# Eight-core decoder layer: quantiser multipliers from the held largest value alone, the bias b1 as one f32 row, the squares summed later, and tile 3's stacks issued ahead of the row loads

## The chip, the cores and the metric

The kernel runs on all 8 cores of one Trainium2 chip. Each core works on its own eight sequences, with nothing exchanged between cores. The metric is the device time of one launch in microseconds (us), which is that of the slowest core; lower is better.

## The reference

The input `x` is (64, 64, 256), a context `c` has the same shape. Three blocks follow, each added to its input and normalised over the 256 channels:

```python
x = layernorm(x + attn(x))          # masked so that every row averages its whole sequence: mean, Wv, Wo, bo
x = layernorm(x + xattn(x, c))      # 8 heads of 8 channels, attention over the 256 channel positions, rotary
x = layernorm(x + ffn(x))

def bitlinear158(x, w, b):          # w: sign-like values -1, 0, 1 times mean|w|
    r = x * rsqrt(mean(x*x) + 1e-5)                 # rms_norm
    s = 127 / clip(max|r|, 1e-5)
    return (clip(round(r*s), -128, 127) / s) @ weight_quant(w).T + b
def ffn(x):
    h = gelu(silu(bitlinear158(x, w1, b1)))         # 256 -> 1024
    h = layer_norm(h) * ln_g + ln_b
    return bitlinear158(h, w2, b2)                  # 1024 -> 256
```

The multiplier of a quantised row is `127/max|r|` times the reciprocal root mean square of that row. As `max|r|` is `max|x|` times the same reciprocal, that reciprocal cancels in the product `r*s`, except where the clip holds. It does not cancel in the scale that the result is multiplied with afterwards.

## The kernel before, in words

A core holds 512 tokens as four tiles (0 to 3) of 128 tokens on the 128 partitions. All is written by hand as five instruction streams, one per engine, which meet at semaphores: SP issues every DMA, in one queue and in program order; POOL does the powers (`pow` with -0.5), splits and small columns; ACT does the exponentials and the other functions; PE (TensorE) the matmuls; DVE (VectorE) the rest. On each engine the order of the calls at the end of its block is the order of work.

**Attention.** For each tile, q and k are made, split into a high and a low f16 part, and copied by DMA into "stacks" of four bands of rows (`stack_part`, L290-296: four DMAs for `k_stack`, four for `q_stack` of a tile). `attention(t)` on PE waits for both stacks of its tile, then `score_set` (L713) writes scores, ACT takes `exp` (L500, 32 of them, eight a tile), `weigh` (L730) multiplies with v. Between the sets, `fill` places steps of the tile before: `turn_o` (L743), `turn_back` (L750), `project_out` (L755). DVE's `second_sum` (L1148 and the rows behind) and `second_norm` (L1162 to L1182) make the tokens of a tile, their largest value, the multiplier `mul2`, the quantised row block `xq`, the result's scale `scale1` and its reciprocal `u_col`.

**b1.** The bias is added inside the matmul, divided by the scale: `up(t)` (L793, L795) first multiplies a column block of `u` with rows of b1, then adds two f16 matmuls, for each of two halves of 512 columns. To do it in bf16 with the precision of f32, b1 is split on POOL into three bf16 parts (`split_b1`), which nine DMAs bring into nine rows (L310), and `u` likewise (`split_u`, five POOL instructions for a tile, L359 and L363); `turn_tokens(t)` (L777, L778) transposes `xq` and multiplies the nine columns of `u` with an identity, `keep_tokens(t)` (L1188, L1190) takes them out of PSUM. SP sends the nine rows, then b2, ln_g and ln_b spread over the partitions (L311 to L313), all between the stacks of tile 2 and those of tile 3.

**Feed-forward.** For each tile ACT does `silu` (L524), `gelu` (L529), `sum_deviations` (L535, a Square with the sum read out), later `sum_squares` (L542) over the normalised row, `quantise_hidden` for tile 2 (L557), and `keep_hidden` (L550), which takes the transposed quantised rows out of PSUM in halves. DVE does `centre_hidden` (L1197), `hidden_norm` (L1205, and the largest value, L1208), `hidden_scales` (L1216 to L1223), `quantise_hidden` for tiles 0, 1 and 3 (L1230), and at the end `third_sum` (L1243), statistics and `third_norm` (L1257). `hidden_scales` waits for POOL's reciprocal root mean square `rmsh`, and this for `sum_squares` of the tile. PE's `turn_hidden` (L808) transposes, `down` (L822) multiplies with w2. Calls of `warm_up` (L630) are matmuls whose result nobody reads.

The calls on PE behind the attention of tile 3:

```python
up(0); weigh(15); turn_tokens(1); turn_o(3); up(1); turn_back(3); project_out(3)
warm_up(2); turn_tokens(2); warm_up(2); up(2); wait y2_made 4, silu_made 2
warm_up(5); turn_tokens(3); warm_up(1); up(3); warm_up(4); turn_hidden(0); down(0)
warm_up(5); turn_hidden(1); turn_hidden(2); down(1); turn_hidden(3); down(2); down(3)
```

Of the kernel before, what the change touches and what calls it, by code (L numbers as in the profile page):

```python
# [28 lines left out]
P = 128  # L29
BATCH, SEQ, DIM = 64, 64, 256  # L30
TILES = BATCH * SEQ // P // CORES
# [16 lines left out]
PARTS = 3  # L48
# [10 lines left out]
def build(nc, x, ctx_in, attn_w, qk_w, rope, vo_w, bo_attn, w1t, w2t, b1, ln_g, ln_b, b2, out):  # L59
    with ExitStack() as stack:  # L60
# [9 lines left out]
        def per_tile(name, shape, dt=F32):  # L70
# [38 lines left out]
        w_step, w_inv, w_step127 = sb("w_step", [P, 2]), sb("w_inv", [P, 2]), sb("w_step127", [P, 2])  # L109
# [32 lines left out]
        u_t = per_tile("u_t", [PARTS * PARTS, P], BF16)  # L142
# [16 lines left out]
        top2, lim2, inv2, mul2, scale1, u_col = (  # L159
            sb(n, [P, TILES]) for n in ("top2", "lim2", "inv2", "mul2", "scale1", "u_col"))  # L160
        sumh, mean_h, neg_mean, devh = (sb(n, [P, TILES]) for n in ("sumh", "mean_h", "neg_mean", "devh"))
        sumsq, msh, rmsh, toph, limh, invh, mulh, scale2 = (
            sb(n, [P, TILES]) for n in ("sumsq", "msh", "rmsh", "toph", "limh", "invh", "mulh", "scale2"))
# [20 lines left out]
        limh_held = sem("limh_held")  # L184
        act_gq_made, last_gq_t_kept = sem("act_gq_made"), sem("last_gq_t_kept")
        b1_split, b1_spread, u_split, eye_b16_made = (sem(n) for n in ("b1_split", "b1_spread", "u_split", "eye_b16_made"))
# [31 lines left out]
        squared, msh_made, rmsh_made, limh_made, invh_made, mulh_made, gq_made = (  # L218
            sem(n) for n in ("squared", "msh_made", "rmsh_made", "limh_made", "invh_made", "mulh_made", "gq_made"))
# [52 lines left out]
        def _(sp):  # L272
# [24 lines left out]
            for t in range(TILES):  # L297
                stack_part(k_parts, 0, k_high, t, K_PART, k_stack[t], k_stacked)
                stack_part(k_parts, 1, k_low, t, K_PART, k_stack[t], k_stacked)
                if t == 1:  # L300

                    sp.dma_start(w_raw[:, 1, :], w2t).then_inc(w_loaded[1], 16)
                    sp.dma_start(b1_s[:, :], b1).then_inc(b1_loaded, 16)
                stack_part(q_parts, 0, q_high, t, Q_PART, q_stack[t], q_stacked)
                stack_part(q_parts, 1, q_low, t, Q_PART, q_stack[t], q_stacked)
                if t == 2:
                    for row in range(PARTS * PARTS):
                        if row == 0:
                            sp.wait_ge(b1_split, 2 * PARTS - 1)
                        sp.dma_start(b1_rows[row:row + 1, :], b1_parts[:, row % PARTS, :]).then_inc(b1_spread, 16)  # L310
                    sp.dma_start(b2_s[:, :], b2.partition_broadcast(P)).then_inc(b2_loaded, 16)  # L311
                    sp.dma_start(ln_g_s[:, :], ln_g.partition_broadcast(P)).then_inc(ln_g_loaded, 16)
                    sp.dma_start(ln_b_s[:, :], ln_b.partition_broadcast(P)).then_inc(ln_b_loaded, 16)  # L313
# [8 lines left out]
        def _(pool):  # L322
# [30 lines left out]
            def split_bf16(whole, parts, left, made, before):  # L353

                for n in range(PARTS):
                    rest = whole if n == 0 else left[n - 1]
                    if n > 0:
                        pool.wait_ge(made, before + 2 * n)
                    nc.gpsimd.tensor_scalar(parts[n], rest.to_broadcast(list(parts[n].shape)), 1.0, 0.0, ALU.mult,  # L359
                                            ALU.add).then_inc(made, 1)  # L360
                    if n < PARTS - 1:
                        pool.wait_ge(made, before + 2 * n + 1)
                        nc.gpsimd.tensor_tensor(left[n], rest, parts[n][:, 0:rest.shape[1]],  # L363
                                                ALU.subtract).then_inc(made, 1)

            def split_b1():
                pool.wait_ge(b1_loaded, 16)
                split_bf16(b1_s[:, :], [b1_parts[:, n, :] for n in range(PARTS)],
                           [b1_left[:, n, :] for n in range(PARTS - 1)], b1_split, 0)

            def split_u(t):

                pool.wait_ge(u_made, t + 1)
                split_bf16(u_col[:, t:t + 1], [u_parts[t][:, n, :] for n in range(PARTS)],
                           [u_left[:, t, n:n + 1] for n in range(PARTS - 1)], u_split, (2 * PARTS - 1) * t)

# [35 lines left out]
            def round_weights(i, part):  # L412

                raw = w_raw[:, i, INNER * part:INNER * part + INNER]
                pool.wait_ge(step_made, 3)
                nc.gpsimd.tensor_scalar(raw, raw, w_inv[:, i:i + 1], ROUND32, ALU.mult, ALU.add).then_inc(w_round, 1)  # L416
# [17 lines left out]
            nc.gpsimd.tensor_scalar(eye_b16[:, :], eye_s, 1.0, 0.0, ALU.mult, ALU.add).then_inc(eye_b16_made, 1)  # L434
# [7 lines left out]
            split_b1()  # L442
# [5 lines left out]
            for t in range(TILES):  # L448
                power2(t)
                if t == TILES - 1:  # L450
# [989 lines left out]
```

## Time and profile before

| | us |
|---|---|
| median of 3 runs | 117.97 (117.96 to 119.62) |
| the profiled execution, its own time | 118.43 |
| its span on the slowest core (core 0) | 116.7 |
| spans of the eight cores | 116.7, 112.3, 109.4, 113.0, 115.7, 111.2, 108.5, 112.6 |
| busy on core 0: PE, DVE, ACT, POOL | 84.5, 72.1, 72.9, 53.3 |

The span is from the first to the last instruction of a core; the execution's own time is 1.73 us more. All times in the rows are counted from the start of the core's span. A row of a timeline gives start, duration, engine, line, operation, output and inputs, count, and in brackets how long the engine had been idle and what ended that. The share of busy time says little here, since no engine is busy throughout; what counts is the stretch at whose end each engine waits.

### The profile page before, as it was taken

What the parts mean: (1) busy time and instruction counts of PE and PEld (TensorE: products, weight loads), DVE (VectorE), ACT (ScalarE), POOL (GpSimd) and SP (SyncE); (2) the same over time, 40 slices, a digit from 0 to 9 for tenths busy, and PEclk for the clock granted to TensorE, in tenths of its full rate; (3) what the DMA queues carried; (4) which work ended last, traced back from release to release, by engine and by line L of the source; (5) the groups of instructions that cost most, each with busy time, mean ns of one, the idle gap of its engine ahead of it and who ended that gap; (6) DMA issues with size and microseconds to landing.
All of it is one profiled execution on the core that took longest, in us unless ns stands there. A gap on an engine that the chain in (4) does not pass through costs nothing. (4 is left out here: it accounts for less than half of the span.)

```text
span 116.7 us, 2118 instructions; the slowest of 8 cores (108.5 to 116.7 us)
## 1 busy us (share of the span) xinstructions
PE 84.5 (72%) x704; PEld 53.5 (46%) x704; DVE 72.1 (62%) x216; ACT 72.9 (62%) x110; POOL 53.3 (46%) x110
## 2 busy tenths in 40 slices
PE   4959999986699789797059999987739320588800
PEld 4956898862244454443024533543525210476500
DVE  1010759779959612497205695287959786999880
ACT  5001127859489989979037389649991999769200
POOL 8602269634685395028200074017687238840340
PEclk9996799999679999999855589999996785559975
DMA  3999933239332121048900000000000000000022
GB/s 67 157 202 276 324 146 98 60 93 303 108 99 65 46 28 11 17 149 122 277 20 6 0 0 0 6 0 3 0 0 0 0 0 0 0 0 0 6 89 97
DMA packets 8654, 8.39 MB, mean 72 GB/s; under 512 B 2241, under 2 KB 7362, under 8 KB 8386
## 3 DMA queue, kind: packets, MB, share of 16 engines
q1 hardware_dynamic: 8642, 8.23, 26.7%
q8 instruction: 7, 0.11, 0.4%
q14 instruction: 5, 0.04, 0.2%
HBM read 5.59 MB, written 0.52 MB: 52 GB/s over the span
## 5 line engine op out<-in xcount | busy, mean ns | idle before, releaser
L500 ACT ACTIVATE probs<-score 128x1024 f32<-128x1024 f32 x32 | 31.3, 1039 | 10.4 <-PE score L713 10.3
L730 PE MATMUL pv<-probs,v_cols 128*32 128x256 f32 x256 | 19.7, 431 | 2.3 <-ACT probs L500 1.6
L630 PE MATMUL score<-ones_mean 128*128 128x128 f32 x54 | 11.8, 381 | 1.5 <-DVE mean_block L1268 1.5
L630 PEld LDWEIGHTS score<-ones_mean 128*128 128x128 f32 x54 | 10.9, 288 | 2.6 <-DVE mean_block L1268 1.5
L730 PEld LDWEIGHTS pv<-probs,v_cols 128*32 128x32 f32 x256 | 7.4, 118 | 10.2 <-issue 4.0
L713 PE MATMUL score<-q_stack,k_stack 32*128 32x256 f16 x128 | 7.4, 305 | 5.0 <-DMA q_stack<-q_parts 4.5
L399 POOL TENSOR_TENSOR rstd<-var,minus_half 128x1 f32<-128x1 f32 x8 | 4.6, 572 | 10.3 <-DVE var L1015 10.3
L359 POOL TENSOR_SCALAR u_parts<-u_col 128x3 bf16<-128x3 f32 x4 | 1.1, 285 | 17.8 <-DVE u_col L1179 17.8
L822 PE MATMUL misc<-ternary,shared 128*128 128x256 f16 x16 | 2.9, 345 | 5.4 <-ACT shared L550 5.4
L713 PEld LDWEIGHTS score<-q_stack,k_stack 32*128 32x128 f16 x128 | 2.2, 95 | 9.5 <-DMA k_stack<-k_parts 4.9
L403 POOL TENSOR_TENSOR rstd<-var,minus_half 128x2 f32<-128x2 f32 x4 | 2.8, 704 | 7.5 <-DVE var L1156 7.5
L524 ACT ACTIVATE w_raw<-score,scale 128x1024 f32<-128x1024 f32 x4 | 4.5, 1118 | 2.6 <-PE score L795 2.6
L333 POOL TENSOR_TENSOR x_s<-x_s,bo_attn_s 128x256 f32<-128x256 f32 x4 | 3.0, 782 | 5.7 <-ACT bo_attn_s L567 4.9
L743 PE MATMUL misc<-vo_w_s,o_raw 128*128 128x72 f32 x32 | 5.3, 317 | 0.5 <-DVE y L1148 0.3
L1205 DVE SCALAR_TENSOR_TENSOR w_raw<-hz,rstdh,ln_b_s 128x1024 f32<-128x1024 f32 x4 | 5.1, 1277 | 0.7 <-POOL rstdh L399 0.7
L743 PEld LDWEIGHTS misc<-vo_w_s,o_raw 128*128 128x128 f32 x32 | 4.7, 225 | 1.7 <-ACT o_raw L506 0.8
L1197 DVE SCALAR_TENSOR_TENSOR hz<-w_raw,mean_h,ln_g_s 128x1024 f32<-128x1024 f32 x4 | 5.0, 1282 | 0.6 <-POOL mean_h L381 0.6
L795 PE MATMUL score<-ternary,xq_t 128*128 128x512 f16 x16 | 5.3, 414 | 0.0
L480 ACT COPY v_cols<-score 128x128 f32<-128x128 f32 x8 | 1.8, 280 | 5.6 <-PE score L679 5.6
L1188 DVE TENSOR_SCALAR xq_t<-misc 128x256 f16<-128x256 f16 x2 | 0.6, 292 | 7.4 <-PE misc L778 7.4
L416 POOL TENSOR_SCALAR w_raw<-w_raw,w_inv 128x1024 f32<-128x1024 f32 x4 | 4.4, 1125 | 1.4 <-DVE w_step L1123 1.4
L1208 DVE TENSOR_REDUCE toph<-w_raw 128x1 f32<-128x1024 f32 x4 | 4.9, 1220 | 0.1
(170 smaller groups left out, 211.3 us busy)
## 6 DMA issues: line engine op xcount, KB each, us to landing
w_raw<-w1t SPq DMA_DIRECT2D x1, 1024.0 KB, 10.9
k_stack<-k_parts SPq DMA_DIRECT2D x16, 64.0 KB, 1.9
q_stack<-q_parts SPq DMA_DIRECT2D x16, 64.0 KB, 2.1
w_raw<-w2t SPq DMA_DIRECT2D x1, 1024.0 KB, 5.9
attn_w_s<-attn_w SPq DMA_DIRECT2D x2, 256.0 KB, 5.1
ln_g_s<-ln_g SPq DMA_DIRECT2D x1, 512.0 KB, 7.5
ln_b_s<-ln_b SPq DMA_DIRECT2D x1, 512.0 KB, 8.9
out<-x SPq DMA_DIRECT2D x4, 128.0 KB, 2.5
```

Of the source, the lines that this page charges most:

```text
L399: nc.gpsimd.tensor_tensor(rstd[:, t:t + 1], var[:, t:t + 1], minus_half[:, :], ALU.pow).then_inc(done, 1)
L416: nc.gpsimd.tensor_scalar(raw, raw, w_inv[:, i:i + 1], ROUND32, ALU.mult, ALU.add).then_inc(w_round, 1)
L500: nc.scalar.activation(probs[n % RING][:, :, :], score[n % SCORE_PAIRS][:, :, :], ACT.Exp, scale=SCALE).then_inc(exped, 1)
L524: nc.scalar.activation(hidden[t], pair[:, :, :].rearrange("p a n -> p (a n)"), ACT.Silu, scale=scale1[:, t:t + 1]).then_inc(silu_made, 1)
L630: nc.tensor.matmul(bank[:, 0:P], ones_mean[:, :], ones_mean[:, :], start=True, stop=True)
L713: last = nc.tensor.matmul(bank, k_stack[t][rows, j, keys], q_stack[t][rows, j, :], start=True, stop=True)
L730: last = nc.tensor.matmul(pv[ROWS * i:ROWS * i + ROWS, j // 2, :], v_cols[t][:, half, QUAD * j + i, :], weights, start=(half == 0 and j % ...
L743: last = nc.tensor.matmul(misc[:, at:at + PAIRS // 2 * V_COLS], o_raw[b][:, P * half:P * half + P], used_rows, start=True, stop=True)
L795: last = nc.tensor.matmul(pair[:, half, :], xq_t[t][:, m, :], w1q[:, m, columns], start=False, stop=(m == 1))
L1197: nc.vector.scalar_tensor_tensor(hz[t % 2][:, :], hidden[t], mean_h[:, t:t + 1], ln_g_s[:, :], ALU.subtract, ALU.mult).then_inc(hz_made, 1)
L1205: nc.vector.scalar_tensor_tensor(hy[t], hz[t % 2][:, :], rstdh[:, t:t + 1], ln_b_s[:, :], ALU.mult, ALU.add).then_inc(hy_made, 1)
L1208: nc.vector.tensor_reduce(toph[:, t:t + 1], hy[t], AX.X, ALU.max, apply_absolute_value=True).then_inc(toph_made, 1)
```

## The change

`second_norm` and the new `hidden_multiplier` make the multiplier as the reciprocal of the held largest value over 127, with no use of the reciprocal root mean square; `scale1` and, in the new `hidden_scale`, `scale2` take it in afterwards. `LEAST_TOP` is the least value that is held. So `sum_squares` is needed only for `scale2`, and ACT's four calls of it stand later, between the calls of `keep_both`. b1 is one f32 row of 1024 on one partition, loaded by one DMA; `u` is one column, transposed in f32, and `up` multiplies the two in f32. `split_b1`, `split_u`, the nine row DMAs and the bf16 identity are gone. SP sends b2, ln_g and ln_b behind the stacks of tile 3. PE has two waits for `silu` more (`turn_hidden(1)`, `down(1)`), DVE's `keep_tokens(3)` stands between `centre_hidden(0)` and `centre_hidden(1)`, POOL's `add_b2(3)` behind `hidden_power(1)`.

```diff
@@ SP
                 stack_part(q_parts, 1, q_low, t, Q_PART, q_stack[t], q_stacked)
-                if t == 2:
-                    for row in range(PARTS * PARTS):
-                        if row == 0:
-                            sp.wait_ge(b1_split, 2 * PARTS - 1)
-                        sp.dma_start(b1_rows[row:row + 1, :], b1_parts[:, row % PARTS, :]).then_inc(b1_spread, 16)
-                    sp.dma_start(b2_s[:, :], b2.partition_broadcast(P)).then_inc(b2_loaded, 16)
...
+            sp.dma_start(b2_s[:, :], b2.partition_broadcast(P)).then_inc(b2_loaded, 16)
...
@@ POOL
             for t in range(TILES):
                 power2(t)
...
-                split_u(t)
...
-            mean_square_power(0)
...
+            for t in range(TILES):
                 mean_square_power(t)
@@ PE, turn_tokens and up
-                pe.wait_ge(u_split, (2 * PARTS - 1) * (t + 1))
+                pe.wait_ge(u_made, t + 1)
...
-                nc.tensor.matmul(bank[0:PARTS * PARTS, 2 * P:3 * P], u_parts[t][:, :, :].rearrange("p a b -> p (a b)"),
-                                 eye_b16[:, :], start=True, stop=True).then_inc(xq_turned, 1)
+                nc.tensor.transpose(bank[0:1, 2 * P:3 * P], u_col[:, t:t + 1], eye_s).then_inc(xq_turned, 1)
...
-                    nc.tensor.matmul(pair[:, half, :], u_t[t][:, :], b1_rows[:, columns], start=True, stop=False)
+                    nc.tensor.matmul(pair[:, half, :], u_t[t][:, :], b1_row[:, columns], start=True, stop=False)
@@ PE, turn_hidden and down
+                if t == 1:
+                    pe.wait_ge(silu_made, 3)
...
+                if t == 1:
+                    pe.wait_ge(silu_made, TILES)
@@ DVE, second_norm
-                nc.vector.reciprocal(inv2[:, now], lim2[:, now]).then_inc(inv2_made, 1)
...
+                nc.vector.reciprocal(mul2[:, now], lim2[:, now]).then_inc(mul2_made, 1)
...
+                nc.vector.tensor_scalar(scale1[:, now], lim2[:, now], rstd2[:, t, 1:2], w_step[:, 0:1], ALU.mult,
                                         ALU.mult).then_inc(scale1_made, 1)
@@ DVE, in the place of hidden_scales
+            def hidden_multiplier(t):
+                now = slice(t, t + 1)
+                dve.wait_ge(toph_made, t + 1)
+                nc.vector.tensor_scalar(limh[:, now], toph[:, now], 1.0 / 127.0, LEAST_TOP / 127.0, ALU.mult,
+                                        ALU.max).then_inc(limh_made, 1)
+                dve.wait_ge(limh_made, t + 1)
+                nc.vector.reciprocal(mulh[:, now], limh[:, now]).then_inc(mulh_made, 1)
+
+            def hidden_scale(t):
+                dve.wait_ge(rmsh_made, t + 1)
+                dve.wait_ge(limh_made, t + 1)
+                nc.vector.tensor_scalar(scale2[:, t:t + 1], limh[:, t:t + 1], rmsh[:, t:t + 1], w_step[:, 1:2], ALU.mult,
+                                        ALU.mult).then_inc(scale2_made, 1)
@@ DVE, the order of the calls
             centre_hidden(0)
+            keep_tokens(last)
             centre_hidden(1)
-            keep_tokens(last)
             hidden_norm(0)
+            hidden_multiplier(0)
+            quantise_hidden(0)
             hidden_norm(1)
-            hidden_scales(0, 1)
-            quantise_hidden(0)
+            hidden_multiplier(1)
+            quantise_hidden(1)
             centre_hidden(2)
             centre_hidden(3)
             hidden_norm(2)
+            hidden_multiplier(2)
             hidden_norm(3)
-            hidden_scales(1, 2)
-            quantise_hidden(1)
-            hidden_scales(3, 1)
+            hidden_multiplier(3)
             quantise_hidden(3)
+            hidden_scale(0)
             third_sum(0)
```

The first place is SP's queue, from the q stacks of tile 1 to those of tile 3. Before:

```order
L295 DMA q_stack<-q_parts 32x4x256 x4
L295 DMA k_stack<-k_parts 32x4x256 x4
L295 DMA q_stack<-q_parts 32x4x256 x4
L310 DMA b_rows<-b_parts 1x128x8 x9
L311 DMA b_s<-b 128x256
L312 DMA ln_g_s<-ln_g 128x1024
L313 DMA ln_b_s<-ln_b 128x1024
L295 DMA k_stack<-k_parts 32x4x256 x4
L295 DMA q_stack<-q_parts 32x4x256 x4
```

After:

```order
L285 DMA q_stack<-q_parts 32x4x256 x4
L285 DMA k_stack<-k_parts 32x4x256 x4
L285 DMA q_stack<-q_parts 32x4x256 x4
L285 DMA k_stack<-k_parts 32x4x256 x4
L285 DMA q_stack<-q_parts 32x4x256 x4
L296 DMA b_s<-b 128x256
L297 DMA ln_g_s<-ln_g 128x1024
L298 DMA ln_b_s<-ln_b 128x1024
```

Line L295 is L285 now. The eight issues of tile 3 come directly behind those of tile 2; the nine issues of `b_rows` are gone, and b2 (`b_s`), ln_g and ln_b follow the last stack.

The second place is ACT, from `sum_deviations` of tiles 2 and 3 (`abs_dump,devh`) to its last instruction. Before:

```order
L535 ACTIVATE abs_dump,devh<-w_raw,neg_mean 128x1024 x2
L542 ACTIVATE abs_dump,sumsq<-w_raw 128x1024
L550 ACTIVATE shared<-pv,minus_round 128x512
L550 ACTIVATE shared<-score,minus_round 128x512
L542 ACTIVATE abs_dump,sumsq<-w_raw 128x1024 x2
L557 ACTIVATE shared<-w_raw,plus_round,mulh 128x1024
L550 ACTIVATE shared<-score,minus_round 128x512 x2
L550 ACTIVATE shared<-pv,minus_round 128x512
L550 ACTIVATE shared<-score,minus_round 128x512 x2
```

After:

```order
L491 ACTIVATE abs_dump,devh<-w_raw,neg_mean 128x1024 x2
L506 ACTIVATE shared<-pv,minus_round 128x512
L506 ACTIVATE shared<-score,minus_round 128x512
L498 ACTIVATE abs_dump,sumsq<-w_raw 128x1024
L506 ACTIVATE shared<-score,minus_round 128x512 x2
L498 ACTIVATE abs_dump,sumsq<-w_raw 128x1024
L513 ACTIVATE shared<-w_raw,plus_round,mulh 128x1024
L498 ACTIVATE abs_dump,sumsq<-w_raw 128x1024
L506 ACTIVATE shared<-pv,minus_round 128x512
L506 ACTIVATE shared<-score,minus_round 128x512
L498 ACTIVATE abs_dump,sumsq<-w_raw 128x1024
L506 ACTIVATE shared<-score,minus_round 128x512
```

L542 is L498 now (`abs_dump,sumsq`, the squares), L550 is L506 (`keep_hidden`), L557 is L513 (`quantise_hidden` of tile 2). The square pass of tile 0, which stood ahead of the gelus, comes behind `keep_both(0)`; that of tile 1 now stands behind `keep_both(1)`, and `keep_both(1)` ahead of tile 2's quantisation.

## Rows read from the trace of the kernel before

**Rows 1.** Cores, span and mean granted clock:

```profile
core 0: 116.7 us, clock 0.849
...
core 3: 113.0 us, clock 0.874
...
core 6: 108.5 us, clock 0.888
```

**Rows 2.** Issues of SP's queue, core 0: start us, us, engine, line, what, count:

```profile
40.25 6.88 SPq L310 DMA_DIRECT2D b_rows<-b_parts  x9
...
49.41 3.99 SPq L295 DMA_DIRECT2D k_stack<-k_parts  x4
53.45 2.61 SPq L295 DMA_DIRECT2D q_stack<-q_parts  x4
```

**Rows 3.** Timeline of core 0, around tile 3 of the attention:

```profile
48.27 0.48 DVE L1148 SCALAR_TENSOR_TENSOR y<-misc,bo_col,tokens 128x256 f32<-128x256 f32 x1 [3.63 <-PE misc L755]
...
59.52 0.62 PE L713 MATMUL score<-q_stack,k_stack 32*128 32x256 f16 x8 [4.47 <-DMA q_stack<-q_parts]
...
71.88 1.28 ACT L597 ACT_TABLE_LOAD   x1
```

**Rows 4.** Timeline of core 6, the same two marks:

```profile
47.45 0.48 DVE L1148 SCALAR_TENSOR_TENSOR y<-misc,bo_col,tokens 128x256 f32<-128x256 f32 x1 [3.63 <-PE misc L755]
...
63.74 1.28 ACT L597 ACT_TABLE_LOAD   x1
```

**Rows 5.** Timelines of DVE and ACT, core 3:

```profile
49.49 0.48 DVE L1148 SCALAR_TENSOR_TENSOR y<-misc,bo_col,tokens 128x256 f32<-128x256 f32 x1 [3.64 <-PE misc L755]
...
66.81 1.28 ACT L597 ACT_TABLE_LOAD   x1
...
85.66 1.11 ACT L524 ACTIVATE w_raw<-score,scale 128x1024 f32<-128x1024 f32 x1 [3.44 <-PE score L795]
```

**Rows 6.** Timeline of PE, core 0, f32 matmuls of 256 columns back to back:

```profile
14.11 1.03 PE L672 MATMUL score<-ctx_s,qk_w_s 128*128 128x256 f32 x4
14.98 1.03 PE L686 MATMUL misc<-tokens,qk_w_s 128*128 128x256 f32 x4
```

**Rows 7.** Timeline of PE, core 6, tile 0's and 2's first FFN matmul and what follows:

```profile
63.02 0.39 PE L793 MATMUL score<-b_rows,u_t 9*128 9x512 bf16 x1
63.34 0.60 PE L795 MATMUL score<-ternary,xq_t 128*128 128x512 f16 x2
...
72.77 0.39 PE L793 MATMUL score<-b_rows,u_t 9*128 9x512 bf16 x1 [0.31 <-DVE u_t L1190]
...
74.38 1.28 PE L630 MATMUL score<-ones_mean 128*128 128x128 f32 x10
78.25 0.27 PE L777 MATMUL misc<-eye,xq 128*128 128x128 f16 x2 [2.59 <-POOL u_parts L359]
```

**Rows 8.** Timeline of core 6, feed-forward part to the last tile:

```profile
81.15 1.11 ACT L524 ACTIVATE w_raw<-score,scale 128x1024 f32<-128x1024 f32 x1 [2.00 <-PE score L795]
...
90.42 0.67 ACT L550 ACTIVATE shared<-pv,minus_round 128x512 f16<-128x512 f16 x1
...
91.56 1.05 ACT L542 ACTIVATE abs_dump<-w_raw 128x1024 f32<-128x1024 f32 x1
...
91.72 1.89 PE L822 MATMUL misc<-ternary,shared 128*128 128x256 f16 x8 [5.13 <-ACT shared L550]
...
93.40 1.79 PE L630 MATMUL score<-ones_mean 128*128 128x128 f32 x10
...
102.28 0.47 DVE L1243 SCALAR_TENSOR_TENSOR y<-score,scale,tokens 128x256 f32<-128x256 f32 x1
```

**Rows 9.** DMA issues of the page, section 6, core 0: KB each, us from issue to landing:

```profile
ln_b_s<-ln_b SPq DMA_DIRECT2D x1, 512.0 KB, 8.9
```

**Rows 10.** Costliest groups of the page, section 5, core 0:

```profile
L1205 DVE SCALAR_TENSOR_TENSOR w_raw<-hz,rstdh,ln_b_s 128x1024 f32<-128x1024 f32 x4 | 5.1, 1277 | 0.7 <-POOL rstdh L399 0.7
...
L1197 DVE SCALAR_TENSOR_TENSOR hz<-w_raw,mean_h,ln_g_s 128x1024 f32<-128x1024 f32 x4 | 5.0, 1282 | 0.6 <-POOL mean_h L381 0.6
...
L1208 DVE TENSOR_REDUCE toph<-w_raw 128x1 f32<-128x1024 f32 x4 | 4.9, 1220 | 0.1
```

More of the change, by code:

```diff
@@ L47 @@
 EPS = 1e-5
-PARTS = 3
+LEAST_TOP = float(1e-5 * np.sqrt(EPS))
 QUANTISED_BY_ACT = 2
@@ L158, in build @@
         var2, rstd2 = sb("var2", [P, TILES, 3]), sb("rstd2", [P, TILES, 2])
-        top2, lim2, inv2, mul2, scale1, u_col = (
-            sb(n, [P, TILES]) for n in ("top2", "lim2", "inv2", "mul2", "scale1", "u_col"))
+        top2, lim2, mul2, scale1, u_col = (
+            sb(n, [P, TILES]) for n in ("top2", "lim2", "mul2", "scale1", "u_col"))
         sumh, mean_h, neg_mean, devh = (sb(n, [P, TILES]) for n in ("sumh", "mean_h", "neg_mean", "devh"))
-        sumsq, msh, rmsh, toph, limh, invh, mulh, scale2 = (
-            sb(n, [P, TILES]) for n in ("sumsq", "msh", "rmsh", "toph", "limh", "invh", "mulh", "scale2"))
+        sumsq, msh, rmsh, toph, limh, mulh, scale2 = (
+            sb(n, [P, TILES]) for n in ("sumsq", "msh", "rmsh", "toph", "limh", "mulh", "scale2"))
         score = [stack.enter_context(nc.psum_tensor(f"score{i}", [P, 2, 512], F32)) for i in range(SCORE_PAIRS)]
@@ L351, in split_q @@
                                         ALU.subtract).then_inc(q_low, 1)
[L353 to L375, printed above, removed]
             def hidden_mean(t):
@@ L449, in _ @@
                 power2(t)
-                if t == TILES - 1:
-                    hidden_mean(0)
-                    hidden_mean(1)
-                split_u(t)
-                if t == TILES - 1:
-                    hidden_power(0)
-                    hidden_power(1)
-                add_b2(t)
-            mean_square_power(0)
-            hidden_mean(2)
-            hidden_mean(3)
-            hidden_power(2)
-            hidden_power(3)
-            for t in range(1, TILES):
+                if t < TILES - 1:
+                    add_b2(t)
+            for t in (0, 1):
+                hidden_mean(t)
+            for t in (0, 1):
+                hidden_power(t)
+            add_b2(TILES - 1)
+            for t in (2, 3):
+                hidden_mean(t)
+            for t in (2, 3):
+                hidden_power(t)
+            for t in range(TILES):
                 mean_square_power(t)
@@ L533, in sum_deviations, with sum_squares @@
                 after(act, deviated, t)
-                after(act, squared, t // 2)
                 nc.scalar.activation(abs_dump[:, :], hidden[t], ACT.Square, bias=neg_mean[:, t:t + 1],
                                      accum_out=devh[:, t:t + 1]).then_inc(deviated, 1)
-            def sum_squares(t, sums_before):
+            def sum_squares(t):
                 after(act, hy_made, t + 1)
                 after(act, squared, t)
-                after(act, deviated, sums_before)
+                act.wait_ge(deviated, TILES)
                 nc.scalar.activation(abs_dump[:, :], hy[t], ACT.Square,
@@ L607, in _ @@
             silu(3)
-            sum_squares(0, 2)
             gelu(2)
@@ L612, in _ @@
             sum_deviations(3)
-            sum_squares(1, 4)
             keep_both(0)
-            sum_squares(2, 4)
-            sum_squares(3, 4)
+            sum_squares(0)
+            keep_both(1)
+            sum_squares(1)
             quantise_hidden(QUANTISED_BY_ACT)
-            keep_both(1)
+            sum_squares(2)
             keep_both(2)
+            sum_squares(3)
             keep_hidden(3, 0)
@@ L787, in up @@
                     pe.wait_ge(w_quant, 2)
[L788 removed]
+                    pe.wait_ge(b1_loaded, 16)
                 if t == 3:
@@ L1183, in second_norm @@
                                         ALU.add).then_inc(xq_made, 1)
+                dve.wait_ge(scale1_made, t + 1)
+                nc.vector.reciprocal(u_col[:, now], scale1[:, now]).then_inc(u_made, 1)
             def keep_tokens(t):
@@ L1350, in _ @@
             keep_last_hidden()
+            hidden_scale(1)
             third_sum(1)
@@ L1354, in _ @@
             third_variance(1)
+            hidden_scale(2)
             third_sum(2)
             third_stats(2)
+            hidden_scale(3)
             third_sum(3)
```

63 lines of the change are left out of this document (15 added, 48 removed).

## The prediction

> **What bounds the kernel now.** I read the spans of the cores first. They differ by 8.2 us: core 0 takes 116.7, core 3 113.0, core 6 108.5 [rows 1], and the time is that of the slowest. So the question is first what core 0 does that core 6 does not. I compare them between two marks: the start of `second_sum(0)` on DVE (in tile 2's attention) and the start of ACT's table load behind the last exponential, which I call E. Core 0 goes from 48.27 to 71.88, that is 23.61 us [rows 3]; core 6 from 47.45 to 63.74, 16.29 us [rows 4]; core 3 from 49.49 to 66.81, 17.32 us [rows 5]. The cause on core 0 stands in PE's timeline: before tile 3's scores PE idles 4.47 us until the DMA of `q_stack` has landed [rows 3], and works slowly for some us afterwards, so the 4.47 become 7.32. On SP the stacks of tile 3 are issued at 49.41 and 53.45, the latter until 56.06, behind 6.88 us of issues for the b1 rows and behind the loads of ln_g and ln_b [rows 2], of which ln_b alone takes 8.9 us to land [rows 9]. The scores start 3.5 us after the last issue.
>
> From E to the end of the span core 6 takes 44.8, core 0 44.8 and core 3 46.2 us [rows 1, 3 to 5]. This is one chain through PE, ACT and DVE, without a DMA until the store. Here the reader is to see who releases whom: PE's `turn_tokens(3)` waits 2.59 us for POOL's split of u [rows 7], `silu(3)` waits 2.00 us on core 6 and 3.44 us on core 3 for `up(3)` [rows 5, 8], and the first `down` waits 5.13 us for ACT [rows 8].
>
> **The stacks of tile 3.** Their eight issues move ahead of nine row issues (removed) and three loads. On core 0 the place is free at 40.25, and eight issues take about 5.3 (2.61 for four), so they are out at 45.6, some 10 us before now; the scores need them at 55.05 (59.52 less the wait). Nothing large is queued ahead of them. I take the stall as gone on every core. The loads that come behind them lose at most a few us, as the row issues are gone too: ln_g is first read at E+11.3, some 18 us later. b2 comes out at about 46, before POOL's first use behind tile 0's multiplier. Each core then takes core 6's 16.29 us between the marks: core 0 reaches E at 64.6, core 3 at 65.8. Of the three shown core 3 is now last, because it starts later, not because it waits; what the loads at the start cost it is not touched by the change. Credit on E of the slowest core: 71.88 - 65.78 = 6.1 us, which the other cores' lateness has already cut from 7.3.
>
> **The b1 row in f32.** Two f32 matmuls of 256 columns take 0.87 us from start to start (14.11 to 14.98, [rows 6]), so 512 columns take 0.87. The bf16 one of 512 columns takes 0.32 from its start to the next (63.02 to 63.34, [rows 7]). The difference is 0.55 for a half; with the load of an f32 weight I take 0.6, so 1.2 for an `up`, 4.8 for four. Bounds: 0 if one row were as cheap as nine bf16 rows, and 2.4 for each `up` if PE ran it at half clock. I stay at 1.2, the price of the nearest row, which is the same operation at full clock.
>
> What hides it? PE works in one order. `up(0)` stands ahead of `weigh(15)`, whose output ACT, PE and DVE pass on to `turn_o(3)`; `up(1)` stands ahead of `turn_back(3)`. So the last tile's tokens come 2.4 us later: `up(2)`, at E+9.03 (72.77), goes to E+11.43. Now `turn_tokens(3)` waits for POOL's split. That goes, as `u_col` is used directly. What is late next is PE itself: `up(2)` and five warm-ups take 2.89 us (72.77 to 74.38+1.28), with the f32 rows 4.09, so `turn_tokens(3)` starts at E+15.5, against E+14.5 now [rows 7]. From there to `silu(3)` it is 2.90 now (78.25 to 81.15) [rows 7, 8], 4.1 with the last pair of f32 rows: E+19.6, against E+17.4 on core 6. Of 4.8 us, 2.2 remain behind the removed wait.
>
> On core 3 `silu(3)` starts at E+18.85 now, 1.44 later than on core 6 [rows 5], since PE had idled for the split there and `up(3)` ran at half clock. With the idle gone I take `up(3)` at full clock on all cores, so core 3 gets 1.4 us back. The Trainium skill, "TensorE: Matmul & The Clock Gate", Part 1, has the throttled clock as the default and activity as what releases it; by that the credit follows, and the slowest core's span would be 112.9 as below. If the clock followed the amount of work instead, the credit would be missing and the span would be 114.3.
>
> **The squares.** `keep_both(0)` comes 9.27 us after `silu(3)` now (81.15 to 90.42) with two square passes in between, of 1.15 and 1.05 us to the next start; without them it is 7.05, so E+26.7, just as now [rows 8]. What was to be won by moving them is eaten by the f32 rows. Then `down(0)` and five warm-ups: 91.72 to 93.40+1.79 is 3.5 us on core 6, up to 4.0 with all at half clock, and as PE stands idle before it as long as now, they stay slow. In PE's order they end at E+31.5 to 32.0. Now the new order on ACT bites: `keep_both(1)` stands ahead of the quantisation of tile 2 and needs `turn_hidden(1)`, which PE has queued behind those warm-ups. Before, ACT did two square passes and then the quantisation in that time. So ACT waits some 3 us behind `sum_squares(0)`, and from E+32.0 to 32.5 has: `keep_both(1)` 1.15, squares 1.1, quantisation 1.15, squares 1.1, `keep_both(2)` 1.15, squares 1.1, the half of tile 3 0.7, together 7.4 (a pass of 1024 columns to the next start 1.14 to 1.15 [rows 8], the halves likewise). That gives E+39.4 to 39.9, then `down(3)` about 1.15, so the last `third_sum` starts at E+40.6 to 41.1, against E+38.54 now (102.28) [rows 8]. That is 2.0 to 2.5 later, and I take 2.3.
>
> **DVE.** Its order is now tile by tile. From `keep_tokens(3)` at E+16.0 it has four of each of `centre` 1.28, `norm` 1.28 and largest value 1.22 [rows 10], less one `centre`, three quantisations of about 0.85, and multipliers of about 0.4 where four small steps cost 0.8. That is 3 x 1.28 + 4 x 2.5 + 2.55 + 1.1 = 17.5, so tile 3's quantisation starts at E+33.5, no later than ACT wants it. It does not bind. The three or four `hidden_scale` of about 0.15 lie in DVE's waits for `down`. `second_norm` loses one step of 0.2 for each tile, which lies in the waits that PE's queue decides. The splits of b1 and the two waits for `silu` cost nothing, as their events are many us past.
>
> **The sum.** The slowest core: E at 65.8, then core 6's 44.8 plus 2.3, together 112.9, against 116.7: 3.8 us less. In the profiled execution's own time that is 118.43 - 3.8 = 114.6; the median is 0.46 below that execution, so 114.2.
>
> **Rivals.**
> 1. *The f32 rows are nearly free.* For it: the matmul has only one row of data. Against it: the records of f32 matmuls here have the same step whatever they hold, 0.22 us for 256 columns. Then `silu(3)` comes about 4.2 earlier than in my chain, all behind it likewise, and the span is 108.7: 110.0 us.
> 2. *The stacks are late all the same*, that is, the DMA engines and not the queue's order hold them up on core 0. Against it: on core 6 the same order left no wait. Then core 0 keeps E at 71.88 and gets the 2.3 on top, 120.3 us.
> 3. *PE's clock falls in the longer stretch.* Slower than before: if the `up` calls run at half clock, each takes 2 x 2.97 = 5.9 where I count 2.97. One such `up` on the path gives 117.2, two give 120.2 and three 123.1; it decides from the second on. For it: PE's clock was low on core 0 after its stall. Against it: no stall is left there, and PE waits under 1 us at any place between E and `up(3)`.
> 4. *The start decides.* The cores come to the first mark up to 2 us apart here, and by chance another core is later in the timed runs; and the stall there is shorter than on core 0. Then the gain is about half, 116.2 us.
>
> **How the numbers follow.** Forecast 0.62; rival 1 0.08; rival 2 0.05; rival 3 0.05; rival 4 0.20. About 2% (2.4 us, below 115.6 or above 120.3) is what a measurement of this kernel can tell from no change. The forecast with its own bounds (0.55 to 0.65 for a half, clock credit or none) lies between 113 and 115.7, so nearly all of it and rival 1 count as faster, with a little of rival 4: 0.71. Rival 3 and part of rival 2 are slower: 0.07. The rest, 0.22, is the same. The range 111.8 to 117.3 leaves out most of rivals 1, 2 and 3.
>
> **What would show it.** Right: no idle of PE before tile 3's scores on any core; 16.3 us between the marks; b1's f32 matmul with 0.85 to 0.95 from its start to the next; `turn_tokens(3)` directly behind the warm-ups; ACT idle some 3 us before `keep_both(1)`; slowest core at about 113, one that starts late. Wrong: a wait for a stack of tile 3, or for ln_g or b2; a step of under 0.5 us for the f32 row; half clock in `up(0)` to `up(2)`; a last `third_sum` before E+39 or after E+42; DVE without a gap from `keep_tokens(3)` to the end.

## The result and the profile after

| | us |
|---|---|
| kernel before, median of 4 runs | 117.97 (117.91 to 119.62) |
| changed kernel, median of 4 runs | 123.19 (120.75 to 127.84) |
| ratio of the comparable runs | 1.024 (1.021 to 1.027): slower |
| profiled execution of the changed kernel | 120.75, span 119.0 (core 3) |

The runs at 125.61 and 127.84 were disturbed executions, which lie over 1.5% above the fastest or have one die behind the other at a lower clock: they are in the median but not in the ratio, and everything below is compared by the undisturbed executions (120.75 and 120.77 us for the changed kernel, 117.9 to 118.0 for the one before). Forecast were 114.2 us and, in the profiled execution, a span of 112.9. So the forecast fails by 6.1 us of span, and in sign.

Cores of the changed kernel, against [rows 1]:

```profile
core 3: 119.0 us, clock 0.840
...
core 5: 116.7 us, clock 0.897
```

The cores now lie within 2.3 us of each other where they were 8.2 us apart, and all are late. SP's queue on core 3, against [rows 2]:

```profile
38.19 2.47 SPq L285 DMA_DIRECT2D k_stack<-k_parts  x4
40.70 2.49 SPq L285 DMA_DIRECT2D q_stack<-q_parts  x4
```

Timeline of core 3, the two marks and silu(3), against [rows 3 to 5]:

```profile
47.43 0.48 DVE L1105 SCALAR_TENSOR_TENSOR y<-misc,bo_col,tokens 128x256 f32<-128x256 f32 x1 [3.64 <-PE misc L711]
...
63.68 1.28 ACT L553 ACT_TABLE_LOAD   x1
...
89.53 1.12 ACT L481 ACTIVATE w_raw<-score,scale 128x1024 f32<-128x1024 f32 x1 [6.25 <-PE score L749]
```

Up to E all is as forecast: the stacks are out at 43.2, PE waits for a stack of tile 3 on no core, and between the marks stand 16.25 us (forecast 16.29). E is at 63.68; on the slowest core by this mark (core 5) it is at 65.10. Everything is lost behind it. `silu(3)` comes at E+25.85 where E+19.6 was forecast, and from there to the end of the span it is 29.5 instead of 27.5. PE's timeline on core 3, against [rows 7]; L747 is the f32 row, L749 the f16 part, L586 the warm-ups:

```profile
62.96 1.12 PE L747 MATMUL score<-b_row,u_t 1*128 1x512 f32 x2
64.01 0.60 PE L749 MATMUL score<-ternary,xq_t 128*128 128x512 f16 x2
...
66.14 1.07 PE L686 MATMUL pv<-probs,v_cols 128*32 128x256 f32 x16
...
68.74 1.12 PE L747 MATMUL score<-b_row,u_t 1*128 1x512 f32 x2
69.80 0.60 PE L749 MATMUL score<-ternary,xq_t 128*128 128x512 f16 x2
70.33 1.73 PE L747 MATMUL score<-b_row,u_t 1*128 1x512 f32 x2
71.99 1.04 PE L749 MATMUL score<-ternary,xq_t 128*128 128x512 f16 x2
...
83.49 2.07 PE L747 MATMUL score<-b_row,u_t 1*128 1x512 f32 x2
85.50 1.03 PE L749 MATMUL score<-ternary,xq_t 128*128 128x512 f16 x2
```

Windows of core 3 (busy time of PE, PEld, DVE, ACT, POOL, then PE's granted clock):

```profile
66.00:69.00 3.00, 2.83 (x29) 1.80 (x29) 0.63 (x3) 1.39 (x2) 0.00 (x0) 1.00 0.03 5
69.00:71.00 2.00, 2.00 (x5) 0.44 (x5) 1.86 (x8) 0.00 (x0) 0.00 (x0) 0.93 0.00 0
71.00:73.00 2.00, 2.00 (x5) 0.54 (x4) 0.33 (x2) 0.00 (x0) 0.72 (x1) 0.50 0.00 0
...
79.00:81.00 2.00, 2.00 (x9) 1.05 (x9) 1.74 (x5) 1.89 (x5) 1.32 (x2) 0.99 0.02 4
81.00:83.00 2.00, 2.00 (x13) 1.94 (x11) 0.04 (x1) 1.99 (x2) 1.83 (x4) 0.50 0.00 0
...
86.00:90.00 4.00, 4.00 (x10) 1.67 (x9) 3.86 (x7) 0.47 (x1) 0.00 (x0) 0.50 0.00 0
```

Read the two views together. The f32 row takes 1.05 us to the next start (62.96 to 64.01), not 0.87. And in the second half of `up(1)` the same operation needs 1.66 (70.33 to 71.99), in `up(3)` 2.01: the granted clock has gone from 1.00 (2.4 GHz) to 0.50 (1.2 GHz), while PE was busy for 2.00 of 2.00 us and had idled for no more than 0.17 us since `up(0)`. It comes back by 79 and falls again behind 81, again with PE busy throughout. This is the outcome of rival 3, the clock at half in `up` calls, but not by way of idle time.

It is so on all cores: in this trace and in that of the repeat further down, every one of the eight cores has stretches of half clock between `up(0)` and the end of `up(3)`. They do not begin at the same call everywhere: in `up(0)` on core 4, in the second half of `up(1)` on core 3, and only in the second half of `up(2)` on core 2.

### The profile page after: what moved, and what is told of

The parts are those of the page before. It is cut to its first block and busy times, and to the rows that moved or that the text cites. A ratio compares the mean times of both kernels' runs of the same rounds, so it can differ in the third digit from the quotient of the medians.

```text
span 119.0 us, 2091 instructions; the slowest of 8 cores (116.7 to 119.0 us)
## 1 busy us (share of the span) xinstructions
PE 91.9 (77%) x712; PEld 57.0 (48%) x712; DVE 71.9 (60%) x208; ACT 72.6 (61%) x110; POOL 43.8 (37%) x84
## 5 line engine op out<-in xcount | busy, mean ns | idle before, releaser
L686 PE MATMUL pv<-probs,v_cols 128*32 128x256 f32 x256 | 18.0, 400 | 2.8 <-ACT probs L457 1.9
L586 PE MATMUL score<-ones_mean 128*128 128x128 f32 x54 | 12.5, 398 | 1.5 <-DVE mean_block L1221 1.5
L586 PEld LDWEIGHTS score<-ones_mean 128*128 128x128 f32 x54 | 11.7, 305 | 2.6 <-DVE mean_block L1221 1.5
L747 PE MATMUL score<-b_row,u_t 1*128 1x512 f32 x16 | 11.5, 807 | 0.3
L371 POOL TENSOR_TENSOR tokens<-tokens,b_s 128x256 f32<-128x256 f32 x4 | 3.3, 835 | 11.9 <-DVE xq L1133 11.9
L669 PE MATMUL score<-q_stack,k_stack 32*128 32x256 f16 x128 | 6.6, 272 | 0.6 <-issue 0.6
L1105 DVE SCALAR_TENSOR_TENSOR y<-misc,bo_col,tokens 128x256 f32<-128x256 f32 x4 | 1.9, 481 | 7.5 <-PE misc L711 7.5
L749 PE MATMUL score<-ternary,xq_t 128*128 128x512 f16 x16 | 6.1, 473 | 0.0
L340 POOL TENSOR_SCALAR neg_mean<-sumh 128x1 f32<-128x1 f32 x4 | 1.2, 310 | 11.3 <-ACT w_raw L486 11.3
L506 ACT ACTIVATE shared<-score,minus_round 128x512 f16<-128x512 f16 x5 | 3.3, 685 | 3.2 <-PE score L764 3.2
L642 PE MATMUL misc<-tokens,qk_w_s 128*128 128x256 f32 x16 | 5.2, 453 | 0.0
L780 PEld LDWEIGHTS misc<-ternary,shared 128*128 128x128 f16 x16 | 1.8, 120 | 6.7 <-ACT shared L506 6.3
L699 PE MATMUL misc<-vo_w_s,o_raw 128*128 128x72 f32 x32 | 4.4, 280 | 0.7 <-DVE y L1105 0.3
```

What stands on the lines that cost most here:

```text
L586: nc.tensor.matmul(bank[:, 0:P], ones_mean[:, :], ones_mean[:, :], start=True, stop=True)
L642: last = nc.tensor.matmul(misc[:, DIM * i:DIM * i + DIM], w, tokens[t][:, :], start=True, stop=True)
L669: last = nc.tensor.matmul(bank, k_stack[t][rows, j, keys], q_stack[t][rows, j, :], start=True, stop=True)
L686: last = nc.tensor.matmul(pv[ROWS * i:ROWS * i + ROWS, j // 2, :], v_cols[t][:, half, QUAD * j + i, :], weights, start=(half == 0 and j % ...
L747: nc.tensor.matmul(pair[:, half, :], u_t[t][:, :], b1_row[:, columns], start=True, stop=False)
L749: last = nc.tensor.matmul(pair[:, half, :], xq_t[t][:, m, :], w1q[:, m, columns], start=False, stop=(m == 1))
```

## The experiments

Times are medians. The experiments ran in three series, each on a chip of its own, with the kernel before run seven times in each. That kernel scatters (114.62 to 119.5, 115.91 to 121.86 and 118.23 to 125.1), and in its trace PE waits for the stacks on seven of the eight cores, for 0.79 to 5.07 us. So I compare the experiments mainly with each other. The first series holds the stacks alone, both kernels that follow it and the 128 rows; the second the 32 rows, the order, the warm-ups and both edits with bf16; the third the repeats and both edits with 128 rows. In the diffs only the lines that matter stand; "..." marks a cut.

**The stacks alone.** The kernel before with SP's loads behind the last stack, all else as it was:

```diff
-                if t == 2:
-                    for row in range(PARTS * PARTS):
...
+            sp.dma_start(b2_s[:, :], b2.partition_broadcast(P)).then_inc(b2_loaded, 16)
+            sp.wait_ge(b1_split, 2 * PARTS - 1)
+            for row in range(PARTS * PARTS):
+                sp.dma_start(b1_rows[row:row + 1, :], b1_parts[:, row % PARTS, :]).then_inc(b1_spread, 16)
```

> The kernel before with one edit: b2, the nine b1 rows, ln_g and ln_b are issued behind tile 3's stacks. Theory (the stacks' wait was worth what the forecast gave it, and the loss comes from b1 in f32): no idle of PE before tile 3's scores, 16.3 us between the two marks on every core, slowest span about 112 us, time about 113.5 us (ratio 0.96). Rival (the wait only hid another one, or the nine row issues behind the stacks make up(0) wait): over 116 us.

113.88 us (113.09 to 114.58), span 112.7 on core 1:

```profile
65.83 0.38 PE L791 MATMUL score<-b_rows,u_t 9*128 9x512 bf16 x1
...
67.54 1.07 PE L728 MATMUL pv<-probs,v_cols 128*32 128x256 f32 x16
...
85.39 1.11 ACT L522 ACTIVATE w_raw<-score,scale 128x1024 f32<-128x1024 f32 x1 [3.43 <-PE score L793]
```

No core waits for a stack. E is at 66.55 on core 1, so `silu(3)` comes at E+18.84. An `up` with bf16 rows takes 1.71 us (65.83 to 67.54). Against the 117.9 of the result's series this part wins 4.1 us, about as forecast, and in the third series, on one chip, 4.3 to 5.2 (113.93 against 118.23 and 119.12). The first series alone would not show it: its one comparable run of the kernel before took 114.62.

**Stacks and the f32 row.** The same, plus b1 as one f32 row, without the splits and the nine row loads; multipliers and squares as before. Of the edit, the line in `up`:

```diff
...
-                    nc.tensor.matmul(pair[:, half, :], u_t[t][:, :], b1_rows[:, columns], start=True, stop=False)
+                    nc.tensor.matmul(pair[:, half, :], u_t[t][:, :], b1_row[:, columns], start=True, stop=False)
```

> The edit of the stacks and b1 as one f32 row, without the new multipliers and squares. Theory (the f32 row costs both 1.05 us where it was 0.32 and the half clock that PE falls to in the second up): slower than the run with the stacks alone by 5 to 7 us, about 119.5 us, with granted clock 0.5 in parts of up(1) to up(3). Rival (the new order of squares and warm-ups on ACT and PE is the main loss): slower than the stacks alone by 3 us or less, about 116 us.

122.03 and 121.06 us (two more runs reach 124.41): 7.7 above the stacks alone, more than the 5 to 7 that were expected. The trace is of a run at 123.91. Core 7, the slowest (span 122.0), has half clock through the whole of `up(2)`, 2.01 us for a step of the f32 row:

```profile
81.90 2.07 PE L753 MATMUL score<-b_row,u_t 1*128 1x512 f32 x2
83.91 1.03 PE L755 MATMUL score<-ternary,xq_t 128*128 128x512 f16 x2
84.87 2.07 PE L753 MATMUL score<-b_row,u_t 1*128 1x512 f32 x2
```

**All but the f32 row.** The changed kernel with b1 and u in bf16 parts again, splits and row loads included. Of the edit, the line in `up`:

```diff
...
-                    nc.tensor.matmul(pair[:, half, :], u_t[t][:, :], b1_row[:, columns], start=True, stop=False)
+                    nc.tensor.matmul(pair[:, half, :], u_t[t][:, :], b1_rows[:, columns], start=True, stop=False)
```

> The changed kernel with b1 in bf16 parts as before (split on POOL, nine rows), all else of the change kept. Theory (f32 is the loss): about 113.5 us, as quick as the stacks alone within 1.5 us, clock 1.0 up to silu(2). Rival (the order on ACT and PE is the loss): 117 us or more.

114.52 us (113.81 to 114.69, one more at 115.65), 0.6 above the stacks alone, with ranges that overlap. So the new multipliers, the later squares and the new order win nothing, and the loss lies in the f32 row.

The clock did not stay at 1.00 up to `silu(2)`, as was expected: with bf16 rows too some cores fall behind `up(2)`. The same code with two edits in the part behind (both edits with bf16, below) shows it on its core 7, where PE had idled 0.46, 0.50 and 0.27 us since `up(1)`:

```profile
75.00:77.00 2.00, 2.00 (x9) 1.68 (x9) 0.95 (x6) 0.37 (x2) 0.64 (x4) 0.55 0.00 0
```

It costs nothing there: `silu(2)` starts 16.6 to 16.7 us behind E on all cores of both kernels.

**The f32 row with 128 rows.** What of it costs: the length of the steps, or the clock? `b1_row` and `u_t` get 128 rows, of which 127 are zeros, so the sum is the same while the matmul reads 128 rows. It adds five memsets on POOL:

```diff
-        b1_row = sb("b1_row", [1, INNER])
+        b1_row = sb("b1_row", [P, INNER])
...
-        u_t = per_tile("u_t", [1, P])
+        u_t = per_tile("u_t", [P, P])
```

> The changed kernel, but the f32 matmul of b1 has 128 rows on both sides, of which 127 hold zeros: the same columns in the same type, with the array's rows in use. Adds five memsets on POOL. Theory (PE's clock falls since a matmul of one row counts for little, though PE is busy without a gap): granted clock 1.0 throughout up(0) to up(2), silu(3) at most 21.5 us after the table load E, slowest span about 114 us, time about 115.5 us. Rival (f32 columns or the load of all cores pull the clock down): clock 0.5 in up(1) or up(2) as in the changed kernel, time about 120.7 us. The step of the f32 matmul: 1.05 us if it belongs to f32 with 512 columns, 0.87 us if it is due to the single row.

115.18 us (114.57 to 115.55), 5.6 below the changed kernel. Core 5, the slowest, span 113.5:

```profile
64.91 1.12 PE L752 MATMUL score<-b_row,u_t 128*128 128x512 f32 x2
65.87 0.59 PE L754 MATMUL score<-ternary,xq_t 128*128 128x512 f16 x2
66.30 1.02 PE L752 MATMUL score<-b_row,u_t 128*128 128x512 f32 x2
...
67.68 1.07 PE L691 MATMUL pv<-probs,v_cols 128*32 128x256 f32 x16
...
84.27 1.11 ACT L486 ACTIVATE w_raw<-score,scale 128x1024 f32<-128x1024 f32 x1 [1.25 <-PE score L754]
```

and its windows:

```profile
66.00:69.00 3.00, 3.00 (x26) 1.15 (x23) 0.56 (x4) 1.29 (x3) 0.70 (x1) 1.00 0.00 0
69.00:71.00 2.00, 1.83 (x11) 1.29 (x11) 1.05 (x4) 1.21 (x2) 0.00 (x0) 1.00 0.03 8
71.00:73.00 2.00, 2.00 (x9) 0.96 (x7) 1.77 (x8) 0.00 (x0) 0.12 (x1) 1.00 0.00 0
```

PE is no busier than in the changed kernel, and before `up(2)` it even waits 1.16 us, but the clock stays at 1.00 in every window from 63 to 83, on all eight cores. With E at 65.62, `silu(3)` is at E+18.65, and it is E+18.64 to 18.66 on all eight. The step of the f32 row is neither of the two that were expected (1.05 or 0.87): it is 0.96 in the first half (64.91 to 65.87) and 0.86 in the second (66.30 to 67.16).

**The f32 row with 32 rows.** The same with 32 rows, 31 of them zeros, for `b1_row` and `u_t` (the memsets stay):

```diff
...
-        b1_row = sb("b1_row", [P, INNER])
+        b1_row = sb("b1_row", [32, INNER])
```

> As the run with 128 rows, but with 32 rows on both sides of b1's f32 matmul, 31 of them zeros. Theory (the clock falls for want of rows in use, by degrees): with a quarter of the rows the clock either holds (time about 115.2 us, as with 128) or falls in some cores as in the changed kernel (over 118 us); the run tells which, no side is forecast. Rival (only the special case of a single row matters): 115.2 us and clock 1.0 through up(2).

119.49 us, and four more runs up to 121.9: between the two. It is not the chip: on the same one the two kernels with 128 rows that follow took 113.3 and 114.0. The trace is of a run at 120.02; its core 7 (span 118.2):

```profile
73.18 1.62 PE L752 MATMUL score<-b_row,u_t 32*128 32x512 f32 x2
```

```profile
69.00:72.00 3.00, 2.83 (x29) 1.82 (x29) 0.78 (x3) 1.39 (x2) 0.00 (x0) 1.00 0.02 5
72.00:75.00 3.00, 3.00 (x7) 0.53 (x6) 2.04 (x9) 0.00 (x0) 0.72 (x1) 0.78 0.00 0
75.00:78.00 3.00, 2.54 (x8) 1.63 (x7) 0.09 (x1) 1.76 (x3) 0.00 (x0) 0.50 0.00 0
```

On cores 2, 3 and 7 the fall sits in the second half of `up(1)`, as on core 3 of the changed kernel; core 1 falls later, at about 81 us, and cores 0, 4, 5 and 6 keep 1.00 from 61 to 87. As the memsets are the same as with 128 rows, they are not what holds the clock there. That some cores fall and others don't is seen in this one trace. `silu(3)` of the profiled executions, from E on, sorts the kernels:

| kernel | silu(3) behind E, lowest to highest of 8 cores |
|---|---|
| nine bf16 rows (stacks alone) | 17.4 to 18.9 |
| f32, 128 rows | 18.64 to 18.66 |
| f32, 32 rows | 20.4 to 22.2 |
| f32, one row (changed kernel) | 22.2 to 27.3 |
| f32, one row (stacks and f32 row) | 22.2 to 27.4 |

An `up` takes 3.18 us with one row (62.96 to 66.14) against 2.77 with 128 (64.91 to 67.68), both at full clock: 1.6 for four. Core 4 with 32 rows, whose steps are those of one row and whose clock stays at 1.00, has `silu(3)` at E+20.4, 1.8 above the 128 rows. What is left of core 3's 7.2 us over the 128 rows, 5.4 to 5.6, is the clock.

**The order on ACT, and the warm-ups.** Two edits on the kernel with 128 rows for the part behind `silu(3)`: tile 2's quantisation ahead of `keep_both(1)`, and then, in another kernel, no warm-ups behind `down(0)`.

```diff
             sum_squares(0)
+            quantise_hidden(QUANTISED_BY_ACT)
             keep_both(1)
             sum_squares(1)
-            quantise_hidden(QUANTISED_BY_ACT)
```

> As the run with 128 rows, with ACT's quantisation of tile 2 ahead of keep_both(1). Theory (ACT's wait of 3 us before keep_both(1) is on the path, since everything behind it queues there): the quantisation of 1.15 us fills the wait, and the time falls by 1.2 us against the run with 128 rows. Rival (DVE or PE ends last anyway): under 0.4 us.

```diff
             down(0)
-            warm_up(5, idle_bank)
```

> As the run with 128 rows, without the five warm-up matmuls behind down(0), whose result nobody reads. Theory (they hold turn_hidden(1) and with it ACT by 2.0 to 2.3 us at half clock): time falls by 2 us, less what the later matmuls lose if the clock stays low longer (three down of 1.05 us more at most 0.9 each, of which one or two are on the path). Rival (they keep the clock up and are worth their time): no change or slower.

The order gives 113.95 us (113.14 to 114.1), 1.2 below the 128 rows, as expected; without the warm-ups it is 113.26 and 113.25 (one more run at 115.95), 1.9 below, near the 2 expected. Both are compared with the 128 rows on another chip (115.18 and, in the repeat, 115.70), and the kernel before took 115.91 or more in this series. Core 3 of each kernel, first the order:

```profile
94.42 1.24 ACT L518 ACTIVATE shared<-w_raw,plus_round,mulh 128x1024 f16<-128x1024 f32 x1 [2.28 <-DVE mulh L1177]
```

then without warm-ups:

```profile
93.57 1.27 ACT L511 ACTIVATE shared<-score,minus_round 128x512 f16<-128x512 f16 x2 [1.37 <-PE score L769]
...
97.14 0.59 PE L769 MATMUL pv<-eye,shared 128*128 128x128 f16 x4 [3.19 <-ACT shared L518]
97.95 1.91 PE L785 MATMUL score<-ternary,shared 128*128 128x256 f16 x8
```

On core 3 of the kernel with 128 rows ACT waits 3.19 us for PE before `keep_both(1)`. The order replaces that by a wait of 2.28 us for DVE's multiplier; dropping the warm-ups shortens it to 1.37, and PE's later wait of 3.19 and `down(1)` at half clock stay. Each edit wins less than the 3.19.

**Both edits together**, once on the kernel with bf16 rows and once on that with 128 rows:

```diff
...
             down(0)
-            warm_up(5, idle_bank)
...
             sum_squares(0)
+            quantise_hidden(QUANTISED_BY_ACT)
             keep_both(1)
```

> The change with b1 in bf16 parts as before, with the quantisation of tile 2 ahead of keep_both(1) and without the five warm-ups behind down(0). Theory: 114.6 us of the run with bf16 parts less 2 to 3 us, about 112 us, quicker than the stacks alone (113.9 us) and the quickest of all. Rival (the edits of the squares are worth nothing once the clock behind down(0) stays low): 113.5 us or more.

> 128 rows, the quantisation of tile 2 ahead of keep_both(1), no warm-ups behind down(0). Theory (both edits shorten the same wait of ACT, so their gains don't add): 112.5 to 113.3 us, as the run without warm-ups. Rival (they add): under 112.3 us.

113.49 us (112.49 to 114.12) where about 112 was expected, and 113.22 us (112.09 to 113.34, one more at 114.76), in the expected range. The two gains don't add: ACT waits 2.2 to 2.3 us for `mulh` as with the order alone. Both lie below every run of the kernel before in their series (115.91 and 118.23 at the least) and below the changed kernel (120.7 at the least), but not, beyond the scatter, below the stacks alone.

**Repeats on a third chip**, without an edit: the changed kernel, the stacks alone, and the 128 rows.

> The changed kernel once more, to stand beside the next three on one chip. Theory: slower than the stacks alone by 6 us or more, clock at half in parts of up(1) to up(3) in most cores. Rival (the first timing caught a bad chip): within 2 us of the run with 128 rows.

> The stacks alone once more, as the mark for the others: about 113.5 us.

> The changed kernel with 128 rows, once more: about 115.0 us, 1.0 to 1.5 us above the stacks alone, 5 us or more below the changed kernel.

121.34 and 120.7 us (two more reach 125.07), 113.93 (113.69 to 114.54) and 115.70 (114.75 to 116.33), beside 118.23 and 119.12 for before. So on one chip the changed kernel is 7.1 above the stacks alone and 5.3 above the 128 rows, and the 128 rows are 1.8 above the stacks alone (1.0 to 1.5 expected). Against before the last two have a ratio of 0.962 (0.950 to 0.974) and 0.974 (0.956 to 0.992); with two runs of before to stand on, this does not settle a gain of 2%. The changed kernel loses the clock at the same place again (core 0, the slowest, span 119.6):

```profile
71.33 1.92 PE L747 MATMUL score<-b_row,u_t 1*128 1x512 f32 x2
```

## Why the prediction was wrong, point by point

- **The stacks: right.** No wait for a stack, 16.25 us between the marks, E of the slowest span's core at 63.68. The latest E is 65.10, 0.7 before the 65.8 I took from core 3. The stacks alone and their repeat show the 4 to 5 us as a gain of this part by itself.
- **The price of the f32 row: mis-sized.** Forecast 0.87 from start to start, from f32 matmuls of 128 rows [rows 6], and 1.2 more for each `up`. Measured 1.05 and 1.47 (3.18 against 1.71). With 128 rows it is 0.96 and 0.86, and 1.06 for an `up`. So with as many rows as in the line I read, the price came out a little under the 1.2, and with one row over it: what I called "the same operation" had another number of rows. Between one row and 128 lie some 1.6 us over the four.
- **The clock: the step that failed.** "With the idle gone I take `up(3)` at full clock on all cores", and against rival 3: "PE waits under 1 us at any place between E and `up(3)`". The waits were indeed short: on core 3, 0.46 us is the longest in the timeline from `up(0)` to `up(3)`. And yet the clock fell to 1.2 GHz, by the windows above with PE busy for 2.00 of 2.00 us; and with 128 rows a wait of 1.16 us before `up(2)` did not lower it. I had priced this case well (5.9 us for an `up` at half clock; `up(3)` took 5.8, 83.49 to 89.29) and gave it 0.05, as I took idle time as what lowers the clock. The other possibility, that "the clock followed the amount of work", I had named and priced at 1.4 us. The kernel before had held a warning: on its core 0, from 60 to 66 us, the clock stands at 0.50 with PE busy for 5.98 of 6.00 us. The experiment with 128 rows is the test: the same f32 matmuls, PE no busier, 127 rows of zeros more, clock 1.00 throughout and 5.6 us less. The Trainium skill, "TensorE: Matmul & The Clock Gate", Part 1, has activity as what releases the throttled clock; if a busy engine is taken as an active one, as I took it, this trace disagrees, with 0.50 at full busy share.
- **silu(3).** E+25.85 for E+19.6. With the clock held (128 rows) it was E+18.65. There the four `up` calls brought 3.8 us more than on core 6 before, of which the removed wait of 2.59 hid as much as I had counted; I had put them at 4.8. So of the 6.25 us missed, -0.95 is my too high price for rows of that kind, 1.6 to 1.8 the longer step of a single row, and 5.4 to 5.6 the clock.
- **ACT behind silu(3): right.** `keep_both(0)` came 7.00 us after `silu(3)` (7.05), `keep_both(1)` 5.44 later (5.3 to 5.8) behind a wait of 3.16 (3), and from its start to the end of ACT's last half of tile 3 it took 7.3 (7.4):

```profile
96.53 0.67 ACT L506 ACTIVATE shared<-pv,minus_round 128x512 f16<-128x512 f16 x1
...
101.97 1.27 ACT L506 ACTIVATE shared<-score,minus_round 128x512 f16<-128x512 f16 x2 [3.16 <-PE score L764]
...
106.36 1.91 PE L780 MATMUL score<-ternary,shared 128*128 128x256 f16 x8
...
108.58 0.69 ACT L506 ACTIVATE shared<-score,minus_round 128x512 f16<-128x512 f16 x1
```

- **`hidden_scale` "in DVE's waits for `down`": wrong, the other 2 us.** DVE on core 3:

```profile
108.81 0.42 DVE L1189 TENSOR_SCALAR shared<-score 128x512 f16<-128x512 f16 x1 [3.38 <-PE score L764]
109.15 0.27 DVE L1175 TENSOR_SCALAR scale<-limh,rmsh,w_step 128x1 f32<-128x1 f32 x1
109.55 0.48 DVE L1196 SCALAR_TENSOR_TENSOR y<-score,scale,tokens 128x256 f32<-128x256 f32 x1
...
112.28 0.26 DVE L1175 TENSOR_SCALAR scale<-limh,rmsh,w_step 128x1 f32<-128x1 f32 x1
112.67 0.48 DVE L1196 SCALAR_TENSOR_TENSOR y<-score,scale,tokens 128x256 f32<-128x256 f32 x1
```

  From 108.81 DVE works with no wait of note up to the last `third_sum` at 112.67. That is 3.4 us after the end of ACT's last half (109.27), where I had 1.15 for `down(3)`, so 2.25 were missed. The kernel before shows two parts. On its core 6 the same stretch took 2.2 us already (from 99.39+0.69 to 102.28 [rows 8]), as DVE makes the sums of tiles 1 and 2 in it too:

```profile
99.39 0.69 ACT L550 ACTIVATE shared<-score,minus_round 128x512 f16<-128x512 f16 x1 [0.21 <-PE score L808]
99.62 0.43 DVE L1237 TENSOR_SCALAR shared<-score 128x512 f16<-128x512 f16 x1 [0.27 <-PE score L808]
```

  That is 1.05 that I had misread from the trace. The other 1.2 are the three scales, each 0.4 to the next start: DVE's own chain, from its half of tile 3 to the last `third_sum`, grew from 2.66 (99.62 to 102.28) to 3.86 (108.81 to 112.67). With the f32 row of 128 rows the same stretch from `silu(3)` to the end takes 29.2 us (84.27 to 113.5), so this part does not hang on the clock of the `up` calls. A kernel that moves the scales was not tried.
- **The sum.** On core 3: E 2.1 us earlier than forecast, `silu(3)` 6.25 later from there, the end 2.0 later from there: 112.9 - 2.1 + 6.25 + 2.0 = 119.0.
- **The range** of 111.8 to 117.3 left out rival 3 from two `up` calls on (120.2), and I had written that it would decide from the second on.

What stays open: why f32 matmuls of one row lower the granted clock, why with 32 rows some cores keep it, why it falls on some cores behind nine bf16 rows without harm to `silu(3)`, and why the step is 0.86 to 0.96 with 128 rows and 1.05 with one or 32.

## What to carry to other kernels

Here an f32 matmul of one row cost PE as much time as one of 128, or more, and cost the clock of what followed: where a bias or a correction is added as a row, try it in bf16 parts, or fill the rows with zeros, and look at the granted clock in windows, not at the busy share. Take the price of an operation from a row with the same number of partitions. And when several edits come together, the one with a known stall behind it can be worth all of the gain: here the order of the DMA queue alone beats the whole change by 7 us (113.9 against 120.8).

## What the runs showed of the hardware that was not expected

- With one-row f32 matmuls of 512 columns the granted clock fell from 1.00 to 0.50 on a PE without a gap; with 128 rows and a PE no busier it stayed at 1.00; with 32 rows it fell on some cores.
- A wait of PE of 1.16 us (128 rows, core 5, before `up(2)`) left the clock at 1.00.
- Two f32 matmul records of 512 columns take 1.05 us from start to start with 1 or 32 rows, and 0.96 or 0.86 with 128: fewer rows are not cheaper.
- DVE's `hidden_scale`, a step on one column, takes 0.4 us to the start of the step that reads it (109.15 to 109.55), of which it is busy for 0.27.
